# Two 64-row products in two row groups of TensorE, one behind the other, in place of two 128-row products per tile

## The chip, the cores and the metric

The program runs on one NeuronCore of a Trainium2 chip. The metric is device time in microseconds (us), the median of repeated executions. Beside it stands one execution that the hardware profiler recorded; all durations below are of that one.

## What is computed

A small vision tower over 32 images of 37 tokens with 192 features: patch embedding, attention, a mixture of 8 experts, a second attention, and a second mixture of experts, each added to the running state `h`. The change lies in the last of these:

```python
probs = jax.nn.softmax(x @ router_w, axis=-1)
gates, idx = jax.lax.top_k(probs, 2)
...
g = jax.nn.silu(jnp.einsum('bsd,edh->bseh', x, w_gate))
u = jnp.einsum('bsd,edh->bseh', x, w_up)
expert_out = jnp.einsum('bseh,ehd->bsed', g * u, w_down)
...
shared = jax.nn.silu(x @ ws_gate) * (x @ ws_up) @ ws_down
return alpha * shared + (1.0 - alpha) * routed
```

`x` is a layer norm of `h` with 192 features. Eight experts of 192 hidden columns and a shared part of 768 make 2304 hidden columns, and these are 18 tiles of 128.

## The kernel before

Tokens are worked on in four chunks of 296 columns. A product in float32 precision is split: every number is a rounded high part plus a low part, and a weight times an activation becomes high x high + low x high + high x low. The 192 features are 128 and a rest of 64. For the rest, the 64 rows of activations stand twice in a tile `xr` of 128 rows: rows 0 to 63 hold their high part, rows 64 to 127 their low part; the rest's weights stand twice too, so one 128-row product gives weight x (high + low).

`split_pass` (L222) makes the five products of one weight tile: `H` x `xh`, `L` x `xh`, `RH` x `xr`, `RL` x `xr`, `H` x `xl`. `H` and `L` are the high and low weights of the 128 features, `RH` and `RL` (in the traces `gate_up_high` and `gate_up_low` beside `xr`) those of the rest. The product `RL` x `xr` is the low rest product. All five add up in one PSUM bank.

The program is eight stages, `window(0)` to `window(7)`; stages 4 to 7 (in the profile from 303.2, 373.6, 432.1 and 482.4 us to 521 us) are the second mixture, one chunk each, 18 tiles each. Each engine has its queue written out in order; `PLAN` says in which tile a piece of the second attention of another chunk stands. Around one tile `t` of stages 4 to 7:

- TensorE (PE): `hidden(w, t)`, the gate part into one of two gate banks and then the up part into the bank `UP`, ten products in all; then `down(w, t - 3)`, five products (L1933 to L1938); then pieces of attention, if any.
- ScalarE (ACT): silu on the gate bank (L1306), then the high copy `zh` of the tile before (L1311).
- VectorE (DVE): up part times the gate weights (L1711, `times_up`, in two halves where a tile spans two experts), then that times the silu (L1724, `times_gate`).
- GpSimd (POOL): the low part of the product (L1115), and in stages 3 and 4 the low parts of the weights of groups of two tiles (L1076 and neighbours), for which the first two products of a group wait.

The waits that bind PE inside `hidden` are these: the gate part waits until `times_gate` of two tiles earlier has freed its bank, and the up part waits for `times_up` of the tile before. `down` waits for `zh` and `z` of its own tile.

Once per chunk the activations of the stage after are made: four transposes of the rest (L303), a copy of it to `xr` by ACT (L321, `rest_act`), its low part by DVE (L326, `rest_dve`), and then `logits` on PE (L1885), which waits for all of them.

Two other pieces of PE's work are named below. `head_sums` (L1837) runs once per chunk: 48 products with weights of 12 columns, into 12 rows of a PSUM bank; each shows as two loads and two products in the profile. `gates_pe` (L405) is four transposes into 9 rows of a bank. In the built program every product carries a part of the array that it uses. It is 128 rows by 128 columns for all products of these stages but L1837 and L405, which are marked 128 by 32.

`token_weights_high` and `token_weights_low` (`pq_h`, `pq_l`) are tiles of the second attention that use rows 0 to 11; the rest was set to zero once.

Of the kernel before, what the change touches and what calls it, by code (L numbers as in the profile page):

```python
# [21 lines left out]
ACT = mybir.ActivationFunctionType  # L22
# [7 lines left out]
NT = NP * RT  # L30
# [95 lines left out]
def body(nc, a, ctx):  # L126
# [89 lines left out]
    def split_pass(eng, out, parts, mov, start=True, stop=True):  # L216

        H, L, RH, RL = parts
        mh, ml, mr = mov
        seq = [(H, mh), (L, mh), (RH, mr), (RL, mr), (H, ml)]  # L220
        for i, (w, m) in enumerate(seq):
            ins = eng.matmul(out, w, m, start=start and i == 0, stop=stop and i == len(seq) - 1)  # L222
        return ins
# [82 lines left out]
    def parts(u):  # L306

        return (xa[0][:], xa[1][:], xa[2][:]) if u is None else (xh[:, u], xl[:, u], xr[:, u])
# [7 lines left out]
        dve.tensor_tensor(parts(u)[1], banks[:, bank, 0:NT], parts(u)[0].bitcast(F32),  # L316
                          ALU.subtract).then_inc(PREP["xl"].sem, 1)

    def rest_act(act, n, u, bank):
        act.wait_ge(PREP["t1"].sem, PREP["t1"].at(n, 1))  # L320
        act.activation(parts(u)[2], banks[:, bank, 0:NT], ACT.Copy).then_inc(PREP["rh"].sem, 1)  # L321

    def rest_dve(dve, n, u, bank):
# [513 lines left out]
        turned_act(act, n, u, MC)  # L837

    def x_rest_act(act, n, u):
        rest_act(act, n, u, MC)  # L840

    def x_main_dve(dve, n, u):
        turned_dve(dve, n, u, MC)
# [5 lines left out]
    def gate_bank(t):  # L849
        return banks[:, 2 + t % 2, 0:NT]  # L850
# [80 lines left out]
    with nc.Block() as block:  # L931
# [889 lines left out]
        def _(pe):  # L1821
# [78 lines left out]
            def hidden(w, t):  # L1900
                s = tile(w, t)
                if s >= 2:
                    pe.wait_ge(times_gate_done, s - 1)
                if s in (0, T0 // 2):
                    pe.wait_ge(f0_lo, 6 if s else 4)
                if w < NC:
                    split_pass(pe, gate_bank(s), [v[:, 128 * t:128 * t + 128] for v in dn0],
                               (xh[:, w % 2], xl[:, w % 2], xr[:, w % 2])).then_inc(hidden_done, 1)
                    return
                c = w - NC  # L1910
                if c == 0 and t % 2 == 0:
                    pe.wait_ge(g_lo, 4 * (t // 2) + 4)
                for k in range(2):
                    if k and s > NF:
                        pe.wait_ge(times_up_done, 2 * (s - NF))
                    split_pass(pe, banks[:, UP, 0:NT] if k else gate_bank(s), groups[t // 2].gate_up(t % 2, k),
                               (xh[:, c % 2], xl[:, c % 2], xr[:, c % 2])).then_inc(hidden_done, 1)

            def down(w, t):
                s, n = tile(w, t), tiles_of(w)  # L1920
# [355 lines left out]
```

## Time and profile before

| | us |
|---|---|
| median of 3 runs (535.61 to 536.77) | 535.66 |
| the profiled execution | 534.93 |
| its span, first to last instruction | 533.1 |

| engine | busy us | share of the span | instructions |
|---|---|---|---|
| PE, products | 470.1 | 88% | 3914 |
| PEld, weight loads | 447.0 | 84% | 3914 |
| DVE | 333.0 | 62% | 1006 |
| ACT | 275.6 | 52% | 626 |
| POOL | 274.2 | 51% | 342 |

The 1.83 us beside the span are launch and end. A product shows with about 0.30 us from its start to its end, but the next one starts long before that end; so starts are compared below, not busy times. PEld is the load of a product's weights into the array; it stands on a row of its own since it can lie beside a running product.

### The profile page before, as it was taken

To read this page: it belongs to the slowest core of one execution; us is meant where nothing else is said; L and a number is where in the kernel's file an instruction comes from. 1 tells how busy PE (TensorE), PEld (TensorE's weight loads), DVE (VectorE), ACT (ScalarE), POOL (GpSimd) and SP (SyncE) were. 2 spreads that over 40 slices of the span, in tenths; PEclk is the share of its full clock that TensorE was granted. 3 is DMA by queue.
4 is the path that set the end of the run, shared out by engine and by line. 5 is a ranking of instruction groups with operands and counts; after the bars stand their busy time and mean duration, and the time that the engine had idled before them with its cause. 6 is when DMAs were issued, how large, how long until landed. Compare 5 with 4: busy or idle time off the path is not lost.

```text
span 533.1 us, 10823 instructions
## 1 busy us (share of the span) xinstructions
PE 470.1 (88%) x3914; PEld 447.0 (84%) x3914; DVE 333.0 (62%) x1006; ACT 275.6 (52%) x626; POOL 274.2 (51%) x342
## 2 busy tenths in 40 slices
PE   3878998989899987797998899689999999999993
PEld 2867977978898986797888789588999999899992
DVE  4445357546566755677856687688956697565541
ACT  4344446564666365665558556475456534534330
POOL 0735533254436332763866599784765166334331
PEclk9989799699899988899999999999999999999998
DMA  8900010400020014000205054010300030003000
GB/s 314 391 1 1 1 41 2 146 2 1 17 79 1 1 37 160 1 2 8 87 2 164 15 166 144 0 38 24 101 19 1 2 106 17 1 2 104 18 2 17
DMA packets 21926, 29.77 MB, mean 56 GB/s; under 512 B 7296, under 2 KB 17352, under 8 KB 21360
## 3 DMA queue, kind: packets, MB, share of 16 engines
q1 hardware_dynamic: 21872, 29.07, 16.6%
q8 instruction: 31, 0.51, 0.4%
q14 instruction: 23, 0.19, 0.1%
HBM read 28.07 MB, written 0.99 MB: 55 GB/s over the span
## 4 chain that ended last, share of the span: by engine, by line
PE 50%; DVE 18%; ACT 11%; issue 7%; POOL 4%; DVEq 0%; POOLq 0%; ACTq 0%
PE banks L222 20%; ACT xn L287 4%; PE banks L664 4%; DVE z_raw L1724 2%; PE banks L640 2%; PE banks L1937 2%; PE banks L1933 2%; PE banks L1938 2%; PE banks L1935 2%; PE banks L1934 2%; PE banks L1837 2%; DVE score_max_recip L550 2%; ACT zh L1311 1%; PE banks L650 1%; DVE h L1636 1%
## 5 line engine op out<-in xcount | busy, mean ns | idle before, releaser
L1115 POOL TENSOR_TENSOR z<-z_raw,zh 128x296 fp32r<-128x296 f32 x136 | 111.9, 824 | 177.9 <-ACT zh L1311 177.9
L1311 ACT ACTIVATE zh<-z_raw 128x296 fp32r<-128x296 f32 x136 | 60.6, 445 | 68.9 <-DVE z_raw L1724 68.6
L1711 DVE TENSOR_TENSOR z_raw<-gates,banks 128x296 f32<-128x296 f32 (+1 forms) x88 | 40.3, 458 | 43.0 <-PE banks L222 34.5
L1306 ACT ACTIVATE banks<-banks 128x296 f32<-128x296 f32 x72 | 29.0, 403 | 50.5 <-PE banks L222 50.4
L222 PE MATMUL banks<-xh,gate_up_high 128*128 128x296 f32 x144 | 46.5, 323 | 3.1 <-DVE z_raw L1724 1.7
L1303 ACT ACTIVATE banks<-banks,pack 128x296 f32<-128x296 f32 x64 | 30.6, 478 | 24.3 <-PE banks L222 24.2
L222 PE MATMUL banks<-xl,gate_up_high 128*128 128x296 f32 x144 | 43.1, 299 | 0.0
L222 PE MATMUL banks<-xr,gate_up_low 128*128 128x296 f32 x144 | 43.1, 299 | 0.0
L222 PE MATMUL banks<-xr,gate_up_high 128*128 128x296 f32 x144 | 43.0, 299 | 0.0
L222 PE MATMUL banks<-xh,gate_up_low 128*128 128x296 f32 x144 | 42.9, 298 | 0.0
L222 PE MATMUL banks<-xh,big 128*128 128x296 f32 x128 | 35.1, 358 | 5.6 <-DVE z_raw L1724 5.1
L2087 PE MATMUL banks<-wtok,patches_high 128*74 128x192 f32 x96 | 27.5, 286 | 10.6 <-DVE wtok L1429 9.1
L287 ACT ACTIVATE xn<-h,nbias,rstd 74x192 f32<-74x192 f32 x64 | 29.7, 537 | 9.9 <-POOL nbias L282 9.8
L1724 DVE TENSOR_TENSOR z_raw<-z_raw,banks 128x296 f32<-128x296 f32 x72 | 32.8, 456 | 2.9
L1724 DVE TENSOR_TENSOR z_raw<-gates,banks 128x296 f32<-128x296 f32 x64 | 29.1, 455 | 6.9 <-ACT banks L1303 6.5
L222 PEld LDWEIGHTS banks<-xh,gate_up_high 128*128 128x128 f32 x144 | 27.1, 188 | 6.0 <-DVE z_raw L1724 3.4
L222 PEld LDWEIGHTS banks<-xh,big 128*128 128x128 f32 x128 | 21.6, 206 | 9.7 <-DVE z_raw L1724 9.1
L222 PE MATMUL banks<-xr,big 128*128 128x296 f32 x128 | 29.5, 314 | 0.0
L222 PEld LDWEIGHTS banks<-xh,gate_up_low 128*128 128x128 f32 x144 | 27.2, 189 | 0.0
L222 PEld LDWEIGHTS banks<-xr,gate_up_low 128*128 128x128 f32 x144 | 27.1, 188 | 0.0
L222 PEld LDWEIGHTS banks<-xl,gate_up_high 128*128 128x128 f32 x144 | 27.1, 188 | 0.0
L2088 PE MATMUL banks<-wtok,patches_high 128*74 128x192 f32 x96 | 27.1, 282 | 0.0
(272 smaller groups left out, 1551.7 us busy)
## 6 DMA issues: line engine op xcount, KB each, us to landing
gates<-gate_rows_of_chunks SPq DMA_DIRECT2D x68, 148.0 KB, 4.0
gate_up_low_raw<-in_w_ffn SPq DMA_DIRECT2D x9, 512.0 KB, 4.6
big_raw<-in_w_ffn SPq DMA_DIRECT2D x3, 1024.0 KB, 14.5
big_raw<-in_patches SPq DMA_DIRECT2D x3, 888.0 KB, 10.7
down_low_raw<-in_w_ffn SPq DMA_DIRECT2D x9, 128.0 KB, 4.6
mid_raw<-in_w_att SPq DMA_DIRECT2D x1, 1152.0 KB, 7.3
mid_raw<-in_patches SPq DMA_DIRECT2D x2, 444.0 KB, 4.1
out<-h SPq DMA_DIRECT2D x4, 222.0 KB
```

Source lines behind the costliest of these rows:

```text
L222: ins = eng.matmul(out, w, m, start=start and i == 0, stop=stop and i == len(seq) - 1)
L287: act.activation(xn_[:, p, 0:D], h1(tile + p), ACT.Identity, bias=nbias[:, p:p + 1], scale=rstd[:, p:p + 1]).then_inc(PREP["xn"].sem, 1)
L550: dve.tensor_reduce(sm[:, p, 0], S, X, ALU.max).then_inc(mx_done.sem, 1)
L664: mm = pe.matmul(out[:, g // 2, g % 2], pts[:, p % 2, g, i, :], vv[:, i, g // 2, g % 2], start=(i == 0), stop=(i == 1))
L1115: pool.tensor_tensor(zl[:, s % RING1], zg[:, s % RING1], zh[:, s % RING1].bitcast(F32), ALU.subtract).then_inc(low_done, 1)
L1303: act.activation(gate_bank(s), gate_bank(s), ACT.Gelu, bias=pack[:, K_DB + t:K_DB + t + 1]).then_inc(activated, 1)
L1306: act.activation(gate_bank(s), gate_bank(s), ACT.Silu).then_inc(activated, 1)
L1311: act.activation(zh[:, s % RING1], zg[:, s % RING1], ACT.Copy).then_inc(high_done, 1)
L1711: dve.tensor_tensor(z[q:q + n], gates[e][q:q + n], banks[q:q + n, UP, 0:NT], ALU.mult).then_inc(times_up_done, 2 * n // 128)
L1724: dve.tensor_tensor(zg[:, s % RING1], src, gate_bank(s), ALU.mult).then_inc(times_gate_done, 1)
L2087: pe.matmul(out, x_high[n % 3][:, s], wt_h[:, w], start=(k == 0), stop=False)
L2088: pe.matmul(out, x_high[n % 3][:, s], wt_l[:, w], start=False, stop=False)
```

## The change

In stages 4 to 7 `hidden` no longer calls `split_pass`. The gate part makes its four other products, the up part makes its four others, and then the two low rest products follow, the gate's and the up part's. Each of them multiplies only 64 rows: the gate's takes rows 0 to 63 of `RL` and of `xr`, the up part's takes rows 64 to 127 of its `RL` and the same rows of `pq_h` or `pq_l`. There ACT has put another copy of the rest's high part, four times in all, ahead of the copy to `xr`. The product of low weights and low activations of the rest, which the old form had as well, is left out. In the built program the two new products are marked 64 by 128, one at row 0, one at row 64. The gate's semaphore step comes with its last product, which is now the ninth of ten.

```diff
-    def rest_act(act, n, u, bank):
+    def rest_act(act, n, u, bank, swapped=None):
         act.wait_ge(PREP["t1"].sem, PREP["t1"].at(n, 1))
+        if swapped is not None:
+            act.activation(swapped, banks[64:128, bank, 0:NT], ACT.Copy)
         act.activation(parts(u)[2], banks[:, bank, 0:NT], ACT.Copy).then_inc(PREP["rh"].sem, 1)
...
     def x_rest_act(act, n, u):
-        rest_act(act, n, u, MC)
+        rest_act(act, n, u, MC, None if u is None else (pq_h, pq_l)[u][64:128, 0:NT])
...
+                u, outs = c % 2, (gate_bank(s), banks[:, UP, 0:NT])
+                weights = [groups[t // 2].gate_up(t % 2, k) for k in range(2)]
                 for k in range(2):
                     if k and s > NF:
                         pe.wait_ge(times_up_done, 2 * (s - NF))
-                    split_pass(pe, banks[:, UP, 0:NT] if k else gate_bank(s), groups[t // 2].gate_up(t % 2, k),
-                               (xh[:, c % 2], xl[:, c % 2], xr[:, c % 2])).then_inc(hidden_done, 1)
+                    H, L, RH, _ = weights[k]
+                    pe.matmul(outs[k], H, xh[:, u], start=True, stop=False)
+                    pe.matmul(outs[k], L, xh[:, u], start=False, stop=False)
+                    pe.matmul(outs[k], RH, xr[:, u], start=False, stop=False)
+                    pe.matmul(outs[k], H, xl[:, u], start=False, stop=False)
+                for k in range(2):
+                    r = slice(64 * k, 64 * k + 64)
+                    pe.matmul(outs[k], weights[k][3][r], xr[r, u] if k == 0 else (pq_h, pq_l)[u][r, 0:NT], start=False, stop=True).then_inc(hidden_done, 1)
```

On PE the last tile of stage 7 reads as follows before; ten products of `hidden`, gate and up, and the first of `down`.

```order
L222 MATMUL banks<-xh,gate_up_high_164 128x296 [waits tile_times_gate]
L222 MATMUL banks<-xh,gate_up_low_166 128x296
L222 MATMUL banks<-xr,gate_up_high_164 128x296
L222 MATMUL banks<-xr,gate_up_low_166 128x296
L222 MATMUL banks<-xl,gate_up_high_164 128x296
L222 MATMUL banks<-xh,gate_up_high_164 128x296 [waits tile_times_up]
L222 MATMUL banks<-xh,gate_up_low_166 128x296
L222 MATMUL banks<-xr,gate_up_high_164 128x296
L222 MATMUL banks<-xr,gate_up_low_166 128x296
L222 MATMUL banks<-xl,gate_up_high_164 128x296
L1933 MATMUL banks<-zh,down_high_159 128x296 [waits tile_high]
```

The same place with the change (line numbers are those of the changed kernel, and a row's size is that of the output, so the 64 rows of L1927 don't show in it):

```order
L1921 MATMUL banks<-xh,gate_up_high_164 128x296 [waits tile_times_gate]
L1922 MATMUL banks<-xh,gate_up_low_166 128x296
L1923 MATMUL banks<-xr,gate_up_high_164 128x296
L1924 MATMUL banks<-xl,gate_up_high_164 128x296
L1921 MATMUL banks<-xh,gate_up_high_164 128x296 [waits tile_times_up]
L1922 MATMUL banks<-xh,gate_up_low_166 128x296
L1923 MATMUL banks<-xr,gate_up_high_164 128x296
L1924 MATMUL banks<-xl,gate_up_high_164 128x296
L1927 MATMUL banks<-xr,gate_up_low_166 128x296
L1927 MATMUL banks<-token_weights_low,gate_up_low_166 128x296
L1943 MATMUL banks<-zh,down_high_159 128x296 [waits tile_high]
```

The two low rest products have moved behind the up part's other products and stand side by side, between a 128-row product of `hidden` and one of `down`. There are ten products per tile as before.

On ACT, the copies of the rest for the last chunk, in stage 6, before:

```order
L312 ACTIVATE xh<-banks 128x296 [waits norm_turned]
L1306 ACTIVATE banks<-banks 128x296 [waits tile_hidden]
L1311 ACTIVATE zh<-z_raw 128x296 [waits tile_down,tile_times_gate]
L321 ACTIVATE xr<-banks 128x296 [waits norm_rest_turned]
L1306 ACTIVATE banks<-banks 128x296 [waits tile_hidden]
```

and with the change:

```order
L312 ACTIVATE xh<-banks 128x296 [waits norm_turned]
L1308 ACTIVATE banks<-banks 128x296 [waits tile_hidden]
L1313 ACTIVATE zh<-z_raw 128x296 [waits tile_down,tile_times_gate]
L322 ACTIVATE token_weights_low<-banks 64x296 [waits norm_rest_turned]
L323 ACTIVATE xr<-banks 128x296
L1308 ACTIVATE banks<-banks 128x296 [waits tile_hidden]
```

One copy more stands ahead of the one to `xr`. DVE, POOL and the DMA queues have the same rows as before.

## Rows read from the trace of the kernel before

**Rows 1.** PE in stages 4 to 7: stretch, its length, busy (instructions), granted clock, DMA share, GB/s.
```profile
303.20:373.60 70.40, 60.56 (x520) 1.00 0.25 73
373.60:432.10 58.50, 57.32 (x516) 1.00 0.11 34
432.10:482.40 50.30, 48.50 (x378) 1.00 0.10 29
482.40:521.00 38.60, 38.60 (x290) 1.00 0.12 39
```
**Rows 2.** Timeline of one tile of stage 7: start, duration, engine, line, operation.
```profile
503.91 0.30 PE L222 MATMUL banks<-xh,gate_up_high 128*128 128x296 f32 x1
503.91 0.19 PEld L222 LDWEIGHTS banks<-xh,gate_up_low 128*128 128x128 f32 x1
...
505.27 0.30 PE L1933 MATMUL banks<-zh,down_high 128*128 128x296 f32 x1
...
505.95 0.30 PE L222 MATMUL banks<-xh,gate_up_high 128*128 128x296 f32 x1
```
**Rows 3.** Timeline where PE went on after a wait.
```profile
367.44 0.19 PEld L222 LDWEIGHTS banks<-xh,gate_up_high 128*128 128x128 f32 x1 [0.25 <-issue]
...
367.55 0.19 PEld L222 LDWEIGHTS banks<-xh,gate_up_low 128*128 128x128 f32 x1
```
**Rows 4.** Timeline where the 12-column products of stage 4 begin.
```profile
361.59 0.29 PE L1938 MATMUL banks<-z,down_rest 128*128 128x296 f32 x1
361.81 0.20 PE L1837 MATMUL banks<-w,const 128*12 128x37 f32 x1
...
361.81 0.10 PEld L1837 LDWEIGHTS banks<-w,const 128*12 128x12 f32 x2 [0.17 <-issue]
```
**Rows 5.** Timeline where the 12-column products of stage 5 begin.
```profile
417.91 0.30 PE L1938 MATMUL banks<-z,down_rest 128*128 128x296 f32 x1
...
418.13 0.10 PEld L1837 LDWEIGHTS banks<-w,const 128*12 128x12 f32 x2 [0.17 <-issue]
```
**Rows 6.** Timeline where the 12-column products of stage 4 end.
```profile
364.77 0.43 PE L1837 MATMUL banks<-w,const 128*12 128x37 f32 x8
...
365.12 0.19 PEld L222 LDWEIGHTS banks<-xh,gate_up_high 128*128 128x128 f32 x1
365.23 0.19 PEld L222 LDWEIGHTS banks<-xh,gate_up_low 128*128 128x128 f32 x1
```
**Rows 7.** Timeline where the 9-column transposes of stage 4 begin.
```profile
369.46 0.29 PE L1938 MATMUL banks<-z,down_rest 128*128 128x296 f32 x1
...
369.46 0.35 PEld L405 LDWEIGHTS banks<-const,pack 74*9 74x9 f32 x4
```
**Rows 8.** Waits of PE in stages 4, 5 and 6: us in total, times, longest.
```profile
PE banks L296 <- ACT xn L287: 2.8, 1, 2.8
...
PE banks L1885 <- DVE xr L326: 0.3, 1, 0.3
...
PE banks L405 <- DVE pack L894: 0.7, 1, 0.7
...
PE banks L296 <- ACT xn L287: 1.2, 1, 1.2
```
**Rows 9.** The chain that ended last, in stage 4: start, duration, what.
```profile
322.51 2.39 POOL ctx_low L1099 x3
...
337.81 0.45 PE banks L296 x4
```
**Rows 10.** ACT's copies of the rest, durations min/median/max in ns.
```profile
L321 ACT ACTIVATE xr<-banks x8: 417/418/442, 79.9 to 467.6; 128x296 fp32r<-128x296 f32 x8
```
**Rows 11.** Timeline of the last tile's elementwise work.
```profile
519.12 0.40 ACT L1306 ACTIVATE banks<-banks 128x296 f32<-128x296 f32 x1 [1.31 <-PE banks L222]
...
519.87 0.46 DVE L1711 TENSOR_TENSOR z_raw<-gates,banks 128x296 f32<-128x296 f32 x1 [1.02 <-PE banks L222]
...
522.33 0.40 PE L1937 MATMUL banks<-z,down_high 128*128 128x296 f32 x1
```

## The prediction

> **What bounds the kernel now.** I first cut the span at the four stages that the change touches. In stages 5, 6 and 7 PE is busy in 57.32 of 58.50 us, 48.50 of 50.30 and 38.60 of 38.60; in stage 4 only in 60.56 of 70.40; its granted clock is full in all four [rows 1]. Busy time overstates PE, since a product shows 0.30 us and the next starts earlier. So I read starts in the timeline of one undisturbed tile. From the first product of `hidden` to the first of `down` there are ten products and 505.27 - 503.91 = 1.36 us, and to the next tile's first product fifteen and 2.04 us [rows 2]. A 128-row product thus holds its place for 0.136 us, and stage 7 is nothing but such places. The load of the next product's weights starts with the product before it, both at 503.91 [rows 2], so it lies wholly beside it. How long a load takes when nothing covers it shows where PE resumes after a wait: the load starts at 367.44, and the next load, which starts with the product, at 367.55 [rows 3], so 0.11 us.
>
> The waits of PE say where it isn't the bound. In stage 4 there are seven kinds, from 2.8 us down to 0.3 us, 9.8 us together; in stage 5 three (0.7 the longest), 1.2 us; in stage 6 three (1.2 the longest), 1.8 us [rows 8]; in stage 7 none before its end. The chain of waits explains stage 4: it leaves PE for POOL at 322.51 and is back on PE only at 337.81 [rows 9]. That stretch lasts as long as the other engines take.
>
> So PE's places are the time of stages 5 to 7, and what a tile gains or loses on PE arrives at the end there almost in full, but in stage 4 mostly not.
>
> **What the change removes.** The low rest products, two per tile in 72 tiles, go from 128 rows to 64. If the two of a pair run at once, a pair holds one place: minus 0.136 us per tile, 9.8 us in all. If they don't, nothing is removed, since a product's place is set by its 296 columns and those stay.
>
> **What it adds on PE.** The pair stands between 128-row products, so in each tile PE goes from products that use the whole array to products that use a part, and back. No 64-row product is in the trace. The nearest rows are those of the 12-column products, the one place where ordinary products use a part of the array. Going in: the last whole product starts at 361.59, and the load for the part starts at 361.81, not at 361.59 [rows 4]. It is held back by 0.22 us, which is 0.09 beyond the whole product's place. Nothing in the trace releases it ("issue"). The entry in stage 5 shows the same, 417.91 and 418.13 [rows 5]. Going out: eight products start from 364.77 on, 0.033 apart, so the last starts at about 365.00 and its place ends at 365.03; the load of the next whole product starts at 365.12, again 0.09 later, and the product itself at 365.23, 0.11 after its load [rows 6]. So a change of the part of the array holds the next load until 0.09 us after the last product's place, and then the load stands bare for 0.11: 0.20 us a change.
>
> A row speaks against this. The 9-column transposes, marked 128 by 32 as well, have their load at 369.46, together with the product before [rows 7], and are not held back. So the bounds of a change are 0 and 0.20 us. I take 0.20: the pair are ordinary products like the 12-column ones, not transposes, and the built program marks the pair with another part of the array than their neighbours.
>
> The Trainium skill bears on this ("TensorEngine Tiling (Array Packing)", Tiling Modes): changing the tiling mode, not just the tile, drains TensorE. By that rule every tile would drain twice; the entries and exits of the 12-column products agree with it, the transposes don't show it, and the sum would be the one below.
>
> **Per tile.** Before: ten places, 1.36 us. After: eight places 1.09, change 0.20, the pair 0.136, change 0.20: 1.624 us. That is 0.264 us more per tile; 4.75 per stage, 19.0 in 72 tiles. Whether the second product's load can lie beside the first's no row shows; with it behind, add 0.11 (a rival below).
>
> **What of it arrives.** PE's present waits swallow part of a PE delay, each no more than its own length and no more than what has built up before it. Stage 4: the wait at 337.81 swallows what ten tiles have built up (2.6 of its 2.8), and others later in the stage most of the rest; of 4.75 I keep 1.0. Stage 5: 0.8 of its 1.2 swallowed. Stage 6: 1.5 of its 1.8. Stage 7: nothing. Lost: 3.75 + 0.8 + 1.5 = 6.05. Arrives: 12.95. If every wait swallows its whole, 19.0 - 4.75 - 1.2 - 1.8 = 11.25; if none does, 19.0.
>
> **What else is added.** Four copies by ACT, 0.42 us each by their neighbour [rows 10], ahead of the copy to `xr` on which `rest_dve` and `logits` wait. PE waited for that chain once, in stage 4, for 0.3 us [rows 8]; there the copy is bare, but stage 4 swallows most of it. Between 0 and 1.7 us; I take 0.3.
>
> **The gate's later signal.** The silu now starts after the ninth product instead of the fifth, and what stands behind it on ACT, the `zh` of the tile before, moves back with it. In an ordinary tile it costs nothing: the silu (0.40) runs beside the `times_up` of the same tile (0.46) [rows 11], and both are done long before the bank is needed two tiles on, or `down` needs `zh`, after two more tiles of 2.04 us. If that cover were gone, `down` would be late next. At the end of stage 7 it is thin: PE already waits for POOL's last product until 522.33 [rows 11], and one more POOL operation may queue behind the later `zh`. I count it as nothing and up to 0.3.
>
> The up part's wait for `times_up` of the tile before has one place less ahead of it (four gate products, not five). The bare change of 0.20 behind the pair gives that back.
>
> The granted clock was 1.00 in stage 4 with PE busy 86% of the time [rows 1]. The changed tile leaves PE without a place's work for 0.4 of 2.3 us, 17%, about as much, so I expect the clock to stay.
>
> **Sum.** 12.95 + 0.3 = 13.2 us, from 534.93 for the profiled execution (533.1 span and 1.83 around it) to 548.2. The median of the runs lies 0.73 above that execution, so 548.9; say 549. This case's own range is 546.9 (all waits swallow) to 557 (none does, all copies bare, the end 0.3 late).
>
> **The rivals.**
>
> *Held back, and not at once.* The changes cost 0.20 each and the second load stands behind the first: 0.264 + 0.11 = 0.374 per tile, 26.9 in all. The waits swallow 5.3, 1.0 and 1.8, and 0.2 for copies comes on top: 19.0, so 554.7. Were the products wholly one after the other it would be 0.40 per tile and 556.5. For it: where a load stood bare the next came 0.11 after it [rows 3]. Against: that row shows loads for the same part of the array.
>
> *Not held back, at once.* This one ends faster. The transposes' row decides [rows 7]: a change costs nothing and the pair shares a place. Then 0.136 x 72 = 9.8 us come off; in stage 4 the waits grow by nearly all of its 2.45, and of the other 7.35 some 6.3 arrive: 6.7, so 529. The point from which it decides: both changes of a tile together under 0.136 us, where the 12-column rows give 0.40.
>
> The Trainium skill would have it so for the pair itself ("TensorE: Matmul & The Clock Gate", Part 3): products in different row groups run concurrently, their starts about 4 ns apart. No row here shows that; alone it gives this rival's sum.
>
> *Not held back, loads in line.* The first 64-row load lies under the product before, the second ends 0.22 after that product's start instead of 0.136, and the pair costs 0.22 instead of 0.272 us: 0.05 per tile, 3.7 in all, 2.5 of it at the end: 533.2.
>
> *Nothing happens.* No hold and no overlap: the pair costs two places as before, and the copies give 0 to 0.5: 536.
>
> **How the numbers follow.** Forecast (held back, at once) 0.44; held back in line 0.29; not held back at once 0.11; not held back in line 0.08; nothing 0.08. The 0.73 for being held back rests on the entries and exits of the 12-column products against one row of transposes. A measurement of this kernel tells about 0.2%, 1.1 us, from no change. Faster by more: 0.11 + 0.08 = 0.19. Within: 0.06 of the last case. Slower: the rest, 0.75. The range of 532 to 559 leaves out the fastest rival (0.11) and some 0.05 above; the forecast's own is 546.9 to 557.
>
> **What would show it.** In the changed trace the load of the first 64-row product should start some 0.22 us after the start of the up part's fourth product, its own product 0.11 later, the second 64-row product within 0.02 us of the first, and the load of `down`'s first product 0.09 after the pair's place. A tile of stage 7 should take 2.30 us instead of 2.04, and the waits of PE in stage 4 should shrink by some 3 us. If the first 64-row load starts together with the product before it, the hold is wrong, and with it the sign. If the two 64-row products start 0.11 or 0.136 apart, the in-line rival is right.

## The result and the profile after

The changed kernel takes 550.06 us (median of four runs, 549.62 to 551.92) against 535.63 for the kernel before on the same chip: 1.0307 times as long on record, with a 95% interval of 1.0264 to 1.0349. The quotient of the two medians is 1.0269, inside that interval; the ratios on record below, too, differ by up to 0.4% from the quotients of the medians beside them. The profiled execution took 549.9 us with a span of 548.1, 15.0 us more than the span before. The runs of one kernel spread with their mean granted clock: of 17 runs of the kernel before, taken beside the last two experiments, the six at 0.965 or more have a median of 532.6 us, the four at 0.955 or less 536.9.

The first view is one pair in a tile of stage 7, the timeline of the kernel after (start, duration, engine, line, operation, and in brackets the idle time ahead and what ended it).

```profile
513.25 0.19 PEld L1924 LDWEIGHTS banks<-xl,gate_up_high 128*128 128x128 f32 x1
513.39 0.30 PE L1924 MATMUL banks<-xl,gate_up_high 128*128 128x296 f32 x1
513.62 0.18 PEld L1927 LDWEIGHTS banks<-xr,gate_up_low 64*128 64x128 f32 x1 [0.17 <-issue]
513.62 0.40 PE L1927 MATMUL banks<-xr,gate_up_low 64*128 64x296 f32 x1
513.62 0.18 PEld L1927 LDWEIGHTS banks<-token_weights_low,gate_up_low 64*128 64x128 f32 x1
513.62 0.40 PE L1927 MATMUL banks<-token_weights_low,gate_up_low 64*128 64x296 f32 x1
513.95 0.19 PEld L1943 LDWEIGHTS banks<-zh,down_high 128*128 128x128 f32 x1
513.95 0.41 PE L1943 MATMUL banks<-zh,down_high 128*128 128x296 f32 x1
514.06 0.19 PEld L1944 LDWEIGHTS banks<-zh,down_low 128*128 128x128 f32 x1
```

The load of L1924 starts at 513.25, one place ahead of its product, as the load between whole products did before [rows 2]. The pair's load does not: like that one it would start at 513.39, and it comes at 513.62, 0.23 us later, with "issue" as the only releaser. Both loads of the pair and both products start at 513.62; in the unrounded records the two loads lie 4 ns apart. The load of `down`'s first product starts at 513.95, and the next load at 514.06, 0.11 later. A load that no product covers is called bare here; a product with a bare load starts in these records together with it, and shows 0.40 us of duration in place of 0.30. The sequence from L1924's product to the second load of `down` is thus 0.136 (place) + 0.09 (hold) + 0.11 (bare load) + 0.136 (the pair's one place) + 0.09 (hold) + 0.11 (bare load). The tile takes 2.298 us (the median of the steps from tile to tile in stage 7) against 2.051 before.

The Trainium skill bears on the pair's own rows ("TensorEngine Tiling (Array Packing)", Tiling Modes): different tiles of the array load and multiply in parallel, and a change of the mode drains. The rows agree with both halves of it: one place for two products, and a held load on either side.

The next view answers to [rows 1]: PE in the four stages of the kernel after, from the first product of a stage to that of the next, the last one up to the last tile's first product (stretch, length, busy time with instructions, granted clock, DMA share, GB/s).

```profile
302.86:377.17 74.31, 67.90 (x520) 0.93 0.23 70
377.17:439.42 62.25, 61.41 (x516) 1.00 0.10 32
439.42:493.06 53.64, 53.01 (x378) 1.00 0.10 29
493.06:533.13 40.07, 40.07 (x269) 1.00 0.11 35
```

By the same cuts the kernel before took 70.44, 58.46, 50.33 and 35.80 us. The difference is +3.87, +3.79, +3.31 and +4.27; stage 4 begins 0.3 us earlier and the end after the last tile is 0.1 longer, which makes the 15.0. In three stages the clock is full; in stage 4 it isn't. The same view in finer stretches of stage 4 shows where.

```profile
338.00:345.00 7.00, 6.84 (x31) 0.54 0.00 0
345.00:352.00 7.00, 6.64 (x47) 1.00 0.01 2
...
358.00:365.00 7.00, 5.98 (x40) 0.76 0.36 103
```

There are two stretches at the lower level of 1.2 GHz, 337.6 to 344.4 and 361.5 to 364.9 us; before, the clock was 1.00 in all of stage 4 [rows 1]. What a lower clock does to the places shows in the chain that ended last, around 344 us (start, duration, what):

```profile
343.86 0.25 PE banks L1922
...
345.13 0.33 PE banks L1927 x2
345.46 0.33 PE banks L1943
```

A whole product holds its place for 0.25 us until 344.4, then for 0.14 again. At the full clock the pair takes 0.33, and the first product of `down` behind it 0.33; each of the two has one change in it.

The waits of PE in stage 4 after (what waited, for whom: us in total, times, longest):

```profile
PE banks L296 <- ACT xn L287: 2.6, 1, 2.6
PE banks L1849 <- DVE token_weights_low L1558: 1.4, 2, 0.8
PE banks L1887 <- DVE xr L328: 1.0, 1, 1.0
PE banks L1921 <- POOL down_rest L1074: 0.6, 1, 0.6
PE banks L1921 <- DVE z_raw L1726: 0.4, 1, 0.4
```

and two rows of the same view of the kernel before that [rows 8] leaves out:

```profile
PE banks L1847 <- DVE token_weights_low L1556: 2.0, 2, 1.1
PE banks L222 <- DVE xa_rest L326: 1.6, 1, 1.6
```

The sum went from 9.8 to 6.2 (a wait of 0.2 for `w` is not shown). One wait is gone (`xa_rest`, 1.6), the one for `token_weights_low` shrank by 0.6, those for `down_rest` and `z_raw` by 0.8 each (1.4 and 1.2 before), the longest lost only 0.2 of its 2.8, and one grew: `logits` waits 1.0 us for the low part in `xr`, where it waited 0.3 [rows 8]. In stage 5 one wait of 0.8 us is left of 1.2 in all, in stage 6 one of 0.5 of 1.8.

Why the `logits` wait grew shows on DVE. Ahead of the low part of the rest stands an update of `h`, and it took longer. First the kernel before, then the kernel after, each with one POOL product (timeline):

```profile
355.37 1.29 POOL L1076 TENSOR_TENSOR gate_up_low<-gate_up_low_raw,gate_up_high 128x512 fp32r<-128x512 f32 x1
355.41 1.46 DVE L1636 SCALAR_TENSOR_TENSOR h<-y,out_rstd_buf,h 74x192 f32<-74x192 f32 x1
```
```profile
355.77 2.65 DVE L1638 SCALAR_TENSOR_TENSOR h<-y,out_rstd_buf,h 74x192 f32<-74x192 f32 x1
...
357.40 0.81 POOL L1117 TENSOR_TENSOR z<-z_raw,zh 128x296 fp32r<-128x296 f32 x1
```

Same instruction, same size, 1.2 us more. In every profile below it takes either 1.43 to 1.46 or 2.64 to 2.69 us, and the table at the end of the experiments says which. What tells the two lengths apart is a POOL product: before, the update ends 0.21 us after POOL's `gate_up_low` product does (356.87 and 356.66), after, 0.21 us after the `z` product that stands two places further on in POOL's queue (358.42 and 358.21).

### The profile page after: what moved, and what is told of

Read it like the earlier page. It is cut to its first block, busy times and chain, and to the rows that moved or that the text cites. A ratio compares the mean times of both kernels' runs of the same rounds, so it can differ in the third digit from the quotient of the medians.

```text
span 548.1 us, 10827 instructions
## 1 busy us (share of the span) xinstructions
PE 488.9 (89%) x3914; PEld 443.4 (81%) x3914; DVE 334.9 (61%) x1006; ACT 278.2 (51%) x630; POOL 274.4 (50%) x342
## 4 chain that ended last, share of the span: by engine, by line
PE 53%; DVE 17%; ACT 11%; issue 6%; POOL 4%; DVEq 0%; ACTq 0%; POOLq 0%
PE banks L222 6%; PE banks L1943 4%; ACT xn L287 4%; PE banks L1927 3%; PE banks L1921 3%; PE banks L1923 3%; PE banks L1922 3%; PE banks L1924 3%; PE banks L666 3%; DVE z_raw L1726 2%; PE banks L1947 2%; PE banks L1944 2%; PE banks L1945 2%; PE banks L1839 2%; PE banks L1948 2%
## 5 line engine op out<-in xcount | busy, mean ns | idle before, releaser
L1924 PE MATMUL banks<-xl,gate_up_high 128*128 128x296 f32 x144 | 43.8, 304 | 0.0
L2097 PE MATMUL banks<-wtok,patches_high 128*74 128x192 f32 x96 | 27.4, 285 | 10.0 <-DVE wtok L1431 8.5
L1927 PE MATMUL banks<-xr,gate_up_low 64*128 64x296 f32 x72 | 29.1, 405 | 0.0
L1943 PE MATMUL banks<-zh,down_high 128*128 128x296 f32 x72 | 29.1, 405 | 0.0
L1924 PEld LDWEIGHTS banks<-xl,gate_up_high 128*128 128x128 f32 x144 | 27.8, 193 | 0.0
L1923 PEld LDWEIGHTS banks<-xr,gate_up_high 128*128 128x128 f32 x144 | 27.6, 192 | 0.0
```

Source lines behind the costliest of these rows:

```text
L1923: pe.matmul(outs[k], RH, xr[:, u], start=False, stop=False)
L1924: pe.matmul(outs[k], H, xl[:, u], start=False, stop=False)
L1927: pe.matmul(outs[k], weights[k][3][r], xr[r, u] if k == 0 else (pq_h, pq_l)[u][r, 0:NT], start=False, stop=True).then_inc(hidden_done, 1)
L1943: pe.matmul(banks[:, 0, 0:NT], H, zh[:, s % RING1], start=(t == 0), stop=False)
```

## The experiments

The theory: each change between a whole and a 64-row product costs 0.20 us, the pair runs at once and holds one place, and what arrives at the end follows from it. Rivals: the 64-row products run one behind the other; fewer rows, the other order or the copies make the cost; the price is one per product rather than one per change.

**Whole products in the new order.** `e1_whole` keeps the order and the copies and makes the last two products with 128 rows.

```diff
                 for k in range(2):
-                    r = slice(64 * k, 64 * k + 64)
-                    pe.matmul(outs[k], weights[k][3][r], xr[r, u] if k == 0 else (pq_h, pq_l)[u][r, 0:NT], start=False, stop=True).then_inc(hidden_done, 1)
+                    pe.matmul(outs[k], weights[k][3], xr[:, u], start=False, stop=True).then_inc(hidden_done, 1)
```

> The changed order, the later signal of the gate and the four copies stay, but the two low rest products use all 128 rows (as before, low weights times both parts). Theory (going to another part of the array and back costs 0.20 us each time): no such change is left, ten places per tile, so 535 to 537, within 0.3% of the kernel before. Rival (the order, the later gate or the copies cost the time): about 550 as with the change.

539.69 us against 533.78, 1.0078 [1.0043, 1.0113], more than the 0.3% expected. The tile of stage 7 takes 2.046 us, as before, and stages 6 and 7 are within 0.2 us of before. So some 2.3% of the 3.07% belong to the 64-row products, and order and copies cost more than the 0.3 us of the prediction. In the profile that more is +0.93 in stage 5 and +2.85 in stage 4, where the clock halves at the same two places as in the changed kernel, without any 64-row product:

```profile
340.60:347.40 6.80, 6.29 (x29) 0.50 0.00 0
...
364.40:367.90 3.50, 3.50 (x18) 0.51 0.20 60
```

(windows of PE in stage 4, columns as above).

**Both products in the same rows.** `e2_same_group` takes rows 0 to 63 for both; the up part's product is then the same term, from the other copy.

```diff
-                    r = slice(64 * k, 64 * k + 64)
-                    pe.matmul(outs[k], weights[k][3][r], xr[r, u] if k == 0 else (pq_h, pq_l)[u][r, 0:NT], start=False, stop=True).then_inc(hidden_done, 1)
+                    r = slice(0, 64)
+                    pe.matmul(outs[k], weights[k][3][r], xr[r, u], start=False, stop=True).then_inc(hidden_done, 1)
```

> Both 64-row products use rows 0 to 63, so they are in one row group (same result as with the change). Theory: two changes of the part as in the changed kernel, and the two products take two places instead of one: 0.40 instead of 0.264 us more per tile than before. The changed kernel's 0.264 brought 14.4 us; 0.136 x 72 = 9.8 more, of which 8 to 9.8 arrive: 558 to 560. Rival (the two row groups did not run at once in the first place): 550 as with the change.

555.44 us, 1.0404 [1.0315, 1.0493]: slower than two row groups, and somewhat below the number expected for it. Its tile takes 2.437 us, 0.139 more than the changed kernel's 2.298, which is one place. The timeline of a tile of stage 7:

```profile
511.54 0.30 PE L1924 MATMUL banks<-xl,gate_up_high 128*128 128x296 f32 x1
511.76 0.53 PE L1927 MATMUL banks<-xr,gate_up_low 64*128 64x296 f32 x2
511.76 0.29 PEld L1927 LDWEIGHTS banks<-xr,gate_up_low 64*128 64x128 f32 x2 [0.17 <-issue]
512.22 0.19 PEld L1943 LDWEIGHTS banks<-zh,down_high 128*128 128x128 f32 x1 [0.16 <-issue]
```

From the pair's load to the next whole load 0.46 us, where two row groups took 0.33. So the two places fold into one only when the rows differ; and between two products of the same part of the array the second load lies beside the first product; only a change lays it bare.

**Four changes per tile.** `e3_apart` puts each 64-row product behind its own part's four others.

```diff
                     pe.matmul(outs[k], H, xl[:, u], start=False, stop=False)
-                for k in range(2):
                     r = slice(64 * k, 64 * k + 64)
```

> The gate's 64-row product stands right behind the gate's other four, the up part's right behind the up part's, so each stands alone between 128-row products. Theory: four changes per tile and no pair: 8 x 0.136 + 2 x 0.136 + 4 x 0.20 = 2.16 us for hidden instead of 1.36, 0.80 more per tile, 57.6 in all, 50 to 57 of it at the end: 586 to 593. Rival (the price belongs to the 64-row products, of which there are still two per tile, not to the changes): 550 to 560.

579.33 us, 1.0843 [1.0759, 1.0928], 6.7 us under the range of the theory and far above the rival. The tile takes 2.821 us, 0.77 more than before: four changes at 0.19 and the same fifteen places. The timeline of a tile of stage 7 has the hold and the bare load four times:

```profile
510.81 0.29 PE L1924 MATMUL banks<-xl,gate_up_high 128*128 128x296 f32 x1
511.03 0.18 PEld L1926 LDWEIGHTS banks<-xr,gate_up_low 64*128 64x128 f32 x1 [0.17 <-issue]
511.36 0.19 PEld L1921 LDWEIGHTS banks<-xh,gate_up_high 128*128 128x128 f32 x1
...
512.10 0.18 PEld L1926 LDWEIGHTS banks<-token_weights_low,gate_up_low 64*128 64x128 f32 x1 [0.17 <-issue]
512.43 0.19 PEld L1942 LDWEIGHTS banks<-zh,down_high 128*128 128x128 f32 x1
```

**Fewer rows without another part of the array.** `e4_rows96` takes 96 rows for both products; the built program marks them 128 by 128. Of the product of low weights and low activations of the rest it makes half.

```diff
-                    r = slice(64 * k, 64 * k + 64)
-                    pe.matmul(outs[k], weights[k][3][r], xr[r, u] if k == 0 else (pq_h, pq_l)[u][r, 0:NT], start=False, stop=True).then_inc(hidden_done, 1)
+                    r = slice(0, 96)
+                    pe.matmul(outs[k], weights[k][3][r], xr[r, u], start=False, stop=True).then_inc(hidden_done, 1)
```

> The two low rest products use rows 0 to 95 in place of the pair, one behind the other (low weights times the high part, and times a part of the low part; the built program marks them 128 by 128). Theory (what costs is the part of the array that a product is marked with): 535 to 537 like whole products. Rival (any product of fewer than 128 rows costs the change): as with both in one row group, 558 to 560.

538.89 us, 1.0079 [1.0034, 1.0124], above the 535 to 537 expected and the same as whole products in this order. The load of the 96-row products lies beside the product ahead of it, one place before their own, and the next whole load is not held (timeline, stage 7):

```profile
512.35 0.43 PE L1927 MATMUL banks<-xr,gate_up_low 96*128 96x296 f32 x2
512.22 0.33 PEld L1927 LDWEIGHTS banks<-xr,gate_up_low 96*128 96x128 f32 x2
512.49 0.19 PEld L1943 LDWEIGHTS banks<-zh,down_high 128*128 128x128 f32 x1
```

So fewer rows alone cost nothing; the price came with the products that the program marks with a part of the array. No run has 64 rows marked as a whole.

**Two pairs behind one another.** `e5_two_pairs` makes the high rest product as a pair as well, which leaves out the rest's high weights times low activations. A tile then has thirteen places (six whole ones, two pairs, five of `down`) and still two changes.

```diff
-                    pe.matmul(outs[k], RH, xr[:, u], start=False, stop=False)
                     pe.matmul(outs[k], H, xl[:, u], start=False, stop=False)
+                for k in range(2):
+                    r = slice(64 * k, 64 * k + 64)
+                    pe.matmul(outs[k], weights[k][2][r], xr[r, u] if k == 0 else (pq_h, pq_l)[u][r, 0:NT], start=False, stop=False)
                 for k in range(2):
```

> Also the high rest products are made as a pair of 64-row products, right ahead of the low pair: eight 128-row products become six, and two pairs stand behind one another between two changes. Left out: the high rest weights times the low part of the activations. Theory (the price is per change of the part, 0.20 us, and a pair holds one place): a tile of stage 7 takes 6 + 2 + 5 places of 0.136 and two changes, 2.17 us, against 2.30 measured with the change; 9.8 us less than it in 72 tiles, about 8 of it at the end: 1.2 to 1.7% over the kernel before. Rival (each pair pays for itself): two pairs pay twice, 2.57 us per tile, 4% or more over the kernel before.

542.99 us against 535.27, 1.0139 [1.0079, 1.0198], and a tile of 2.170 us: 0.128 less than with one pair. The timeline shows the second pair following like any next product:

```profile
512.01 0.18 PEld L1926 LDWEIGHTS banks<-xr,gate_up_high 64*128 64x128 f32 x1 [0.17 <-issue]
...
512.12 0.19 PEld L1929 LDWEIGHTS banks<-xr,gate_up_low 64*128 64x128 f32 x1
512.12 0.19 PEld L1929 LDWEIGHTS banks<-token_weights_low,gate_up_low 64*128 64x128 f32 x1
512.48 0.19 PEld L1945 LDWEIGHTS banks<-zh,down_high 128*128 128x128 f32 x1 [0.17 <-issue]
```

The second pair's loads come 0.11 after the first's, when the first products begin, and no hold lies between. The price is per change, and a pair saves one place.

**Order alone and copies alone.** `e6_order` is `e1_whole` without the four copies; `e7_copies` is the kernel before with the copies.

```diff
     def x_rest_act(act, n, u):
-        rest_act(act, n, u, MC, None if u is None else (pq_h, pq_l)[u][64:128, 0:NT])
+        rest_act(act, n, u, MC)
```

> The changed order (gate's four, up's four, then both low rest products) with whole products and without the four copies. e1_whole measured 0.8% for order and copies together, where my prediction had 0.3 us. Theory now (the later signal of the gate holds up ACT, and what stands behind it reaches PE's waits in stages 4 and 5 later): most of the 0.8% is here, 0.4 to 0.8%. Rival (the copies do it): 0 to 0.2%.

> The kernel before with the four copies alone, in the old order with whole products. Theory now (the order does it): 0 to 0.2%, at most 1.7 us. Rival (each copy holds up logits by 0.42 us, PE idles and its clock falls): 0.4 to 0.8%.

The order alone: 536.89 us, 1.0020 [0.9985, 1.0054]. The copies alone: 537.27, 1.0030 [0.9999, 1.0060]. The order came out lower than expected, the copies a little higher. Both intervals hold 1, so neither alone can be told from no change. Their sum, 0.5%, lies inside the interval of the two together (0.43 to 1.13%), so plain addition is not excluded; how the 0.78% divides is not settled. In stage 5 the profiles add up: +0.48 and +0.43 against +0.93 of `e1_whole`.

The order's 0.48 in stage 5 can be followed. First ACT's silu of one tile in the kernel before, then in `e6_order`, then PE's wait for the gates in `e6_order` (timelines and waits, stage 5):

```profile
422.44 0.40 ACT L1306 ACTIVATE banks<-banks 128x296 f32<-128x296 f32 x1 [0.42 <-PE banks L222]
```
```profile
424.82 0.40 ACT L1308 ACTIVATE banks<-banks 128x296 f32<-128x296 f32 x1 [0.97 <-PE banks L1926]
```
```profile
PE banks L407 <- DVE pack L896: 1.2, 1, 1.2
```

The silu waits 0.55 us longer for the gate part's last product. Behind it in ACT's queue stands an activation for the gates (L1297 before), behind that DVE's work on them, and behind that `gates_pe`, which waited 0.7 us before [rows 8]. `e1_whole` and `e4_rows96`, with the same order, show 1.2 as well, and `e7_copies` and `e10_gates_product`, with the old one, 0.7.

**Idle products ahead of the waits.** `e8_busy` is the changed kernel with products that nothing reads ahead of tiles 8 and 13 of stage 4; `e9_before_busy` has the same in the kernel before.

```diff
-    BUSY_FIRST = {(0, 8): 8, (0, 14): 8, (1, 6): 3, (1, 8): 8, (1, 13): 3, (1, 14): 5, (2, 14): 4}
+    BUSY_FIRST = {(4, 8): 12, (4, 13): 5, (0, 8): 8, (0, 14): 8, (1, 6): 3, (1, 8): 8, (1, 13): 3, (1, 14): 5, (2, 14): 4}
```

> The changed kernel with idle products of TensorE (12 and 5, like those that the kernel has elsewhere) ahead of two long waits of stage 4. In the changed kernel's trace the granted clock fell to half twice in stage 4, from about 338 and 361 us on, 6.8 and 3.4 us long, and the stage took 3.9 us more where I had 1.0. Theory (the fall of the clock is what stage 4 lost beyond my term): the clock stays full in stage 4, and the time is 2 to 3 us shorter than the changed kernel, 2.3 to 2.7% over the kernel before. Rival (stage 4 is as long for its waits alone): same as the changed kernel or longer, 3.0 to 3.4%.

> The kernel before with the idle products of e8_busy. Its runs lie at mean granted clocks from 0.95 to 0.97, and the slower ones at the lower clocks. Theory (stage 4's waits let the clock fall in some of its runs too): the clock stays full in stage 4 in the profile, and the time is 0.1 to 0.5% under the kernel before. Rival (its stage 4 keeps the clock anyway, and the idle products stand on the path): 0 to 0.5% over it.

`e8_busy`: 549.75 us, 1.0265 [1.0203, 1.0328]; `e9_before_busy`: 533.60 against 535.23, 0.9982 [0.9953, 1.0011], which can't be told from no change. Nor can `e8_busy` be told from the changed kernel by the runs, since the intervals overlap. Its profile has the clock full in stages 4 to 7, and stage 4 is 2.3 us shorter, the others as they were (windows of PE, stage 4):

```profile
303.20:375.20 72.00, 68.13 (x555) 1.00 0.25 72
```

In the profile the expected amount came, but it doesn't prove the expected reason: the `h` update took 1.43 us in this execution, so `logits` did not wait at all, and the clock and the wait went together. `e9_before_busy` keeps them apart, by one profiled execution. Its `h` update took the longer time, 2.67 us, its idle products took up most of the wait, and its clock stayed full: from tile 12 to tile 15 it lost 1.20 us. `e7_copies` and `e10_gates_product`, with the same `h` update and the halved clock, lost 2.72 and 2.78 there (table below). So some 1.5 us of that loss goes with the clock. The places say the same: 3.4 us at 0.25 a place in place of 0.136 is 1.55 us lost, an estimate.

**Ordinary products in place of the transposes.** `e10_gates_product` takes the kernel before and makes the 9-column transposes, the row that spoke against the forecast [rows 7], into ordinary products with the identity, marked 128 by 32 like the transposes. It has one execution, the profiled one: 536.0 us against a median of 535.23, within the 1 us expected.

```diff
-            mm = pe.transpose(banks[0:GR, bank, RT * p:RT * p + RT], gx[:, p, :], ident[0:RT, 0:RT])
+            mm = pe.matmul(banks[0:GR, bank, RT * p:RT * p + RT], gx[:, p, :], ident[0:RT, 0:RT], start=True, stop=True)
```

> The kernel before with the 9-column transposes made as ordinary products with the identity; they stay marked 128 by 32. They were the one row against my price for a change of the part of the array. Theory (transposes aren't held, ordinary products of a part are): where they don't wait for the gates, their first load starts 0.22 us after the start of the product before, and the next whole load about 0.09 after their last place. Rival (what counts is something else about the 12-column products): the load starts together with the product before, as the transposes' did. The time is that of the kernel before, within 1 us.

The way out in stage 4, first in the kernel before, then in this one (timelines):

```profile
369.59 0.42 PE L405 MATMUL banks<-const,pack 74*9 74x74 f32 x4
369.79 0.19 PEld L222 LDWEIGHTS banks<-xh,gate_up_high 128*128 128x128 f32 x1
```
```profile
369.66 0.67 PE L405 MATMUL banks<-const,pack 74*9 74x74 f32 x8
370.26 0.19 PEld L222 LDWEIGHTS banks<-xh,gate_up_high 128*128 128x128 f32 x1
```

Eight products (two for each of the four) start 0.064 us apart from 369.66 on, so the last starts at 370.11 and its place ends at 370.17; the next whole load comes at 370.26, 0.09 later. Of the transposes in stage 4 the last starts at 369.79 in the unrounded records, and the next whole load with it. In stages 5 and 6 the ordinary products show the same 0.156 us from the last one's start to the next load as in stage 4. The transposes do not repeat theirs. The exit of stage 5 in the kernel before:

```profile
426.50 0.42 PE L405 MATMUL banks<-const,pack 74*9 74x74 f32 x4 [0.66 <-DVE pack L894]
426.77 0.19 PEld L222 LDWEIGHTS banks<-xh,gate_up_high 128*128 128x128 f32 x1
426.88 0.19 PEld L222 LDWEIGHTS banks<-xh,gate_up_low 128*128 128x128 f32 x1
```

The last transpose starts at 426.69 in the unrounded records and its place ends at 426.75; the next whole load comes at 426.77, 0.08 after that start, and stands bare for 0.11. Stage 6 shows the same. There PE had waited ahead of the transposes, in stage 4 it had not. So on the way out ordinary products of a part of the array hold the next load by 0.08 to 0.16 us longer than transposes with the same mark, but transposes are not free of a hold in two of the three exits. The way in shows nothing, since the ordinary products waited for the gates in each stage.

This run shows something else too. It has neither the new order nor the copies nor 64-row products, and its stage 4 takes 73.06 us, 2.62 more than before, with the clock halved for twice 3.4 us and a `logits` wait of 1.5. The table sets the kernels side by side; the shift of a tile is the start of its first product, counted from the start of stage 4, against the same in the kernel before.

| kernel | `h` update, us | `logits` wait, us | shift of tile 12 | shift of tile 15 | stage 4 | stage 5 |
|---|---|---|---|---|---|---|
| before | 1.46 | 0.3 | | | 70.44 | 58.46 |
| after | 2.65 | 1.0 | 0.68 | 3.59 | 74.31 | 62.25 |
| `e1_whole` | 2.66 | 1.5 | 0.11 | 2.80 | 73.29 | 59.39 |
| `e2_same_group` | 1.44 | none | 0.97 | 1.58 | 72.56 | 64.20 |
| `e3_apart` | 1.43 | none | 1.07 | 2.87 | 74.64 | 70.25 |
| `e4_rows96` | 2.66 | 1.5 | 0.09 | 2.77 | 73.26 | 59.45 |
| `e5_two_pairs` | 2.65 | 1.3 | 0.59 | 3.31 | 73.86 | 60.13 |
| `e6_order` | 2.69 | 1.5 | 0.14 | 2.90 | 73.40 | 58.94 |
| `e7_copies` | 2.64 | 1.5 | 0.01 | 2.73 | 73.14 | 58.89 |
| `e8_busy` | 1.43 | none | -0.11 | 1.28 | 71.96 | 62.23 |
| `e9_before_busy` | 2.67 | 0.4 | -0.71 | 0.49 | 71.03 | 58.47 |
| `e10_gates_product` | 2.67 | 1.5 | -0.33 | 2.45 | 73.06 | 58.80 |

In every profile where the `h` update takes the longer time and `logits` waits 1.0 us or more, the clock halves for 3.4 us behind it, and tiles 13 to 15 lose 2.6 to 2.8 us (2.66 in the changed kernel, from 0.93 at tile 13 to 3.59). The stretch at the lower clock near 340 us costs nothing at the end: in the changed kernel it takes the shift from 0.91 at tile 9 to 2.67 at tile 10, and by tile 12 later waits have brought it to 0.68. One of these is the wait for `xa_rest`: it is 1.6 us long in `e6_order` and `e10_gates_product` as in the kernel before, and gone in every kernel whose clock fell there for 6.8 us, `e1_whole`, `e4_rows96` and `e7_copies` among them.

## Why the prediction came out, and where it missed

**The hold of 0.20 us per change: right.** The first 64-row load starts 0.23 us after the up part's fourth product (0.22 forecast), the load of `down` 0.09 after the pair's place, and `e3_apart` gives 0.19 per change. That fewer rows alone are not the cause is shown by `e4_rows96`, where the products are marked as whole ones; that the price is per change and not per product, by `e3_apart` and `e5_two_pairs`.

**At once, not in line: right.** 4 ns apart, and `e2_same_group` costs 0.139 us more per tile.

**The row against it.** The transposes are an exception in part. On the way out `e10_gates_product` shows ordinary products with the same mark held for longer, yet in stages 5 and 6 of the kernel before the load behind the transposes too came late, 0.08 us after the last one's start, and stood bare. For the way in it stays open.

**Per tile: right in size.** 0.264 forecast, 0.247 measured.

**What of it arrives: right for stages 6 and 7, less than forecast in stage 5, in stage 4 right in the sum and wrong in the place.** Forecast 3.95, 3.25 and, for the 17 steps to the last tile, 4.5; measured 3.79, 3.31 and 4.27. In stage 5 that agreement is luck: 0.93 of the 3.79 came with order and copies in `e1_whole`, so the changes brought 2.86. In stage 4 the changed kernel takes 1.02 more than `e1_whole`, whose clock fell at the same two places, where the forecast kept 1.0 of 4.75. The 3.6 us by which PE's waits shrank are not all due to the changes, since `e1_whole` had lost 1.0 of them already. And the sentence "the wait at 337.81 swallows what ten tiles have built up (2.6 of its 2.8)" failed: that wait is still 2.6 us long, and it is 2.8 in `e1_whole` as before. Only 0.91 us had built up by tile 9, since the waits ahead had swallowed the rest. And the chain that ends this wait starts behind PE's own work, with a DVE and an ACT step between it and POOL's: its POOL part begins at 322.74 where it began at 322.51 [rows 9], with stage 4 itself beginning 0.34 earlier, so the wait's end moved back with PE, by 0.35 us in the time of the trace, 0.69 from the start of the stage. A wait swallows only what builds up after its own chain has left the engine.

**The clock: wrong.** "So I expect the clock to stay" compared mean shares of work over a stage. The clock fell to 1.2 GHz twice in stage 4, and stayed full in stages 5 to 7, whose tiles have the same 0.4 us without a place's work. `e2_same_group` with as much of it per tile and `e3_apart` with twice as much kept it full in stage 4 too, and five kernels without any 64-row product lost it there. So the changes of the part of the array are neither needed for the fall nor enough for it. In the changed kernel the first fall, at 337.61, came near the end of a wait of 2.6 us (until 338.16), the second, at 361.50, 1.7 us behind one of 1.0 (until 359.80). A wait alone doesn't decide it: the kernel before waited 2.8 us at the first place [rows 8] at a clock that stayed full [rows 1]. With idle products ahead of those waits both kernels' profiles show the full clock. What lowers it is not shown further than that.

**What else is added: the mis-sized term.** I took 0.3 us, since `logits` had waited for 0.3 us once. Tiles 13 to 15 lost 2.66 us instead: 0.7 us more of waiting behind the longer `h` update, some 1.5 in the 3.4 us at half clock (by `e9_before_busy` against `e7_copies`), and 0.5 in the two tiles' own changes. `e1_whole`, with no 64-row product, lost 2.85 in stage 4; that and the changes' 1.02 make the 3.87 where the forecast had 1.0 and a part of the 0.3. The excess, some 2.6 us, is more than the 1.8 us by which the span missed (15.0 against 13.2). It is not the mechanism that the term was sized by: the copy to `xr` ended 0.35 us ahead of the `h` update, so the copies did not set this wait. And `e10_gates_product`, with neither order nor copies, shows the same loss in its profile, so the profiled execution of before may be the rarer case. Why the `h` update ends behind the one POOL product or the other isn't settled.

**The gate's later signal: right for stage 7, wrong for stage 5.** In stage 7 PE waits for nothing behind it, and the end behind the last tile is only 0.1 us longer, where up to 0.3 was allowed. But "in an ordinary tile it costs nothing" left out what else stands behind the silu on ACT: in stage 5 of `e6_order` the later silu makes PE wait 0.5 us longer for the gates. In the changed kernel, whose PE comes to that place later, the wait is 0.8.

So the two changes per tile made some 11 to 12 us where the sum had 12.95: 11.2 by the stages of the changed kernel against those of `e1_whole` (1.02 + 2.86 + 3.19 + 4.08), 12.3 by the ratios on record (1.0307 - 1.0078, of 535.6), whose intervals of 0.4% leave some 3 us either way. The rest of the loss came beside them, as in `e1_whole`, most of it in stage 4 and with a fall of the clock that the prediction had not expected. So the forecast of 548.9 us came within 1.2 us of the measured 550.06 partly by luck: by the profiles the changes brought 1.8 us less than their term, and the rest 3.8 us (15.0 - 11.2) where 0.3 was forecast.

## What to carry to other kernels

Two 64-row products in different row groups save one place (0.136 us at 296 columns), and going into and out of them costs two changes of some 0.20 us; so one pair among whole products loses, and by these numbers it takes three pairs behind one another (0.41 against 0.40, an estimate) to come out even. Before crediting a wait with swallowing a delay, look where the chain that ends it starts: if it starts behind the delayed work, the wait's end moves too. And compare a stage of one profile with several kernels that leave that stage alone before a loss of two or three us in it is put down to a change.

## What the runs showed of the hardware

A load held by a change of the part of the array comes 0.09 us after the last product's place, and then stands bare for 0.11; the same numbers were found for 12-column products, 64-row products and, on the way out, 9-column ordinary products. The 9-column transposes were followed by a load 0.00 us (stage 4) or 0.08 us (stages 5 and 6) after the last one's start, against 0.16 for ordinary products. Products of 96 rows are marked as whole ones and pay nothing. The loads of a pair in two row groups start 4 ns apart. At the lower clock a place takes 0.25 us, against 0.136 at the full one.

One and the same DVE instruction, 74 by 192 elements, took 1.43 to 1.46 us in four kernels' profiles and 2.64 to 2.69 in eight, with nothing in between, and started beside the same POOL instruction, `gate_up_low`. In all twelve it ended 0.21 to 0.22 us after a POOL product: in the four after `gate_up_low`, in the eight after the `z` product two places further on. POOL's `down_rest` product between the two took 0.56 to 0.58 us in the four and 0.45 to 0.47 in the eight. That DVE waits for POOL there, and POOL in the shorter form for DVE, is read from these ends; no run moved either engine's work to test it.
